# Two-layer graph kernel: the last two blocks of every chunk of groups 3 to 8 multiplied as high and low parts

### What does this kernel compute?

```python
h = relu(layernorm(x))                       # x: 6144 x 128, adj: 6144 x 6144, float32
xn = layernorm(h) * g_in + b_in
gate = argmax(xn @ Wn + bn + gumbel(u))      # 0 or 1 for each row
view2 = (adj * gate[:, None] * gate[None, :]) @ xn
f = sigmoid(concat([xn, view2]) @ Wg + bg)
x = x + layernorm(f * (xn @ W1 + b1) + (1 - f) * (view2 @ W2 + b2) + h)
h = relu(layernorm(x))
H = h @ W.T + b                              # a masked softmax over adj weighs the rows of H
x = x + softmax(where(adj > 0, leaky_relu(adj * s + adj * r.T), -9e15)) @ H
```

### What was edited?

The test for a split chunk loses its parity: every chunk from 36 to 107 is split, so 72 instead of 36. The high and low parts of `gated` are now made for all 12 pieces of four tiles. The two buffers for the parts of `adj` stay two, so GpSimd now waits for the chunk two before the one that it splits, where it waited for the one four before.

```diff
-            GS = NC // 2 * SB * D
+            GS = NC * SB * D
...
         def is_split(q):
-            return QS <= q < QX and q % 2 == 1
+            return QS <= q < QX
 
         def split_nth(q):
-            return (q - QS) // 2
+            return q - QS
...
             def split_gated(m):
 
-                n = 2 * m + 1
+                n = m
                 here, late = slice(m * SB, (m + 1) * SB), slice((n + 1) * CB - SB, (n + 1) * CB)
                 pool.wait_ge(*piece_vec.at(n, "gated"))
                 pool.tensor_copy(gated_hi[:, here, :], gated[:, late, :]).then_inc(gated_split.sem, 1)
...
                 pool.wait_ge(chunk_full[q % RINGS], 16 * (q // RINGS + 1))
                 if k >= SPLITS:
-                    pool.wait_ge(chunk_summed, q - 2 * SPLITS + 1)
+                    pool.wait_ge(chunk_summed, q - SPLITS + 1)
                 pool.tensor_copy(hi, late).then_inc(adj_split.sem, 1)
                 pool.wait_ge(adj_split.sem, adj_split.at(k, "hi"))
                 pool.tensor_tensor(lo, late, hi.bitcast(F32), ALU.subtract).then_inc(adj_split.sem, 1)
 
-            for m in range(NC // 2):
+            for m in range(NC):
                 split_gated(m)
             for q in range(QX):
                 if is_split(q):
                     split_adj(q)
-            pool.wait_ge(adj_split.sem, adj_split.all((QX - QS) // 2))
+            pool.wait_ge(adj_split.sem, adj_split.all(QX - QS))
...
                         if late == 0:
-                            pe.wait_ge(gated_split.sem, gated_split.at(c // 2, "lo"))
+                            pe.wait_ge(gated_split.sem, gated_split.at(c, "lo"))
                             pe.wait_ge(adj_split.sem, adj_split.at(k, "lo"))
-                        b, cols = c // 2 * SB + late, slice(late * PW, (late + 1) * PW)
+                        b, cols = c * SB + late, slice(late * PW, (late + 1) * PW)
```

### What did one profiled run look like?

One profiled execution on the slowest core, in us unless ns is written; L12 is line 12 of the kernel. 1 busy time (PEld: TensorE's weight loads), 2 busy tenths in 40 slices (PEclk: granted clock), 3 DMA queues, 4 the chain that ended last, 5 costly groups with the idle time before them and its releaser, 6 DMA issues.

```text
span 1484.5 us, 24998 instructions
## 1 busy us (share of the span) xinstructions
PE 1435.9 (97%) x8921; PEld 1118.3 (75%) x9013; DVE 1200.3 (81%) x1671; ACT 983.7 (66%) x1113; POOL 432.7 (29%) x239
## 2 busy tenths in 40 slices
PE   6999999999999999789999999999999999999999
PEld 3555555555554444689999999999999999999998
DVE  5666456455554678899999999999999999999991
ACT  3333211111110233789999999999999999999996
POOL 0000044544441100033333333333333333333330
PEclk9999999999999999899999999999999999999999
DMA  7999898888889988445555555555555555555500
GB/s 255 297 296 315 287 353 320 325 316 325 314 323 365 396 336 319 178 142 184 178 177 177 177 180 181 187 187 179 182 185 180 183 188 184 178 177 177 183 19 8
DMA packets 114388, 338.19 MB, mean 228 GB/s; under 512 B 9632, under 2 KB 58784, under 8 KB 89760
## 3 DMA queue, kind: packets, MB, share of 16 engines
q1 hardware_dynamic: 82656, 312.37, 60.7%
q10 hardware_dynamic: 31680, 25.17, 5.1%
HBM read 321.77 MB, written 15.73 MB: 227 GB/s over the span
## 4 chain that ended last, share of the span: by engine, by line
PE 85%; DVE 6%; ACT 6%; issue 3%; ACTq 0%; DMA 0%; DVEq 0%
PE psum L1054 34%; PE psum L915 25%; PE psum L1042 13%; ACT probT L734 3%; PE psum L989 2%; PE psum L997 1%; PE psum L928 1%; PE psum L1029 1%; PE psum L913 1%; PE psum L911 1%; PE psum L912 1%; ACT scratch L590 1%; DVE moments L1139 1%; DVE scratch L1282 1%; PE psum L947 1%
## 5 line engine op out<-in xcount | busy, mean ns | idle before, releaser
L1054 PEld LDWEIGHTS psum<-feats,probT 128*128 128x128 f32 x4416 | 514.3, 192 | 41.2 <-ACT probT L734 28.5
L1054 PE MATMUL psum<-feats,probT 128*128 128x128 f32 x4416 | 527.6, 276 | 6.3 <-ACT probT L734 1.4
L915 PE MATMUL psum<-ring_mem,gated 128*128 128x512 f32 x1008 | 450.1, 594 | 0.9 <-DVE gated L1272 0.9
L915 PEld LDWEIGHTS psum<-ring_mem,gated 128*128 128x128 f32 x1008 | 190.0, 191 | 207.1 <-issue 201.6
L734 ACT ACTIVATE probT<-psum 128x1024 f32<-128x1024 f32 x288 | 288.2, 1016 | 19.3 <-PE psum L1042 8.0
L524 POOL TENSOR_SCALAR mask<-stage 128x1024 uint8<-128x1024 f32 x46 | 127.4, 2769 | 376.8 <-DVE lows L1458 376.8
L524 POOL TENSOR_SCALAR mask<-early 128x1024 uint8<-128x1024 f32 x44 | 121.8, 2769 | 254.6 <-DVE lows L1458 254.6
L1042 PE MATMUL psum<-ident,stage 128*128 128x128 f32 x1152 | 141.8, 273 | 0.4 <-ACT stage L725 0.4
L725 ACT ACTIVATE stage<-stage,lows 128x3072 f32<-128x3072 f32 x48 | 137.0, 2854 | 0.0
L1042 PEld LDWEIGHTS psum<-ident,stage 128*128 128x128 f32 x1152 | 128.0, 141 | 6.7 <-issue 5.6
L1042 PE MATMUL psum<-ident,early 128*128 128x128 f32 x1056 | 129.9, 273 | 0.0
(11 more groups left out here) (142 smaller groups left out, 1702.7 us busy)
## 6 DMA issues: line engine op xcount, KB each, us to landing
ring_mem<-in_adj_cols_dram SPq DMA_DIRECT2D x144, 1024.0 KB, 6.6
early<-in_adj_dram SPq DMA_DIRECT2D x72, 512.0 KB, 4.2
stage<-in_adj_dram SPq DMA_DIRECT2D x72, 512.0 KB, 4.2
early<-in_adj_dram SPq DMA_DIRECT2D x24, 1024.0 KB, 4.8
stage<-in_adj_dram SPq DMA_DIRECT2D x24, 1024.0 KB, 4.8
early<-in_adj_dram SPq DMA_DIRECT2D x48, 256.0 KB, 2.8
stage<-in_adj_dram SPq DMA_DIRECT2D x48, 256.0 KB, 2.8
scratch<-carry ACTq DMA_DIRECT2D x12, 768.0 KB, 6.2
```

The lines of the kernel that those rows point to most:

```text
L915: mm = pe.matmul(acc0[g % 3], gated[:, c * CB + j, :], slot0[:, j, :], start=c == 0 and j == 0, stop=stop)
L1054: mm = pe.matmul(acc1[j % 2], probT[u % 2][:, t * P:(t + 1) * P], feats[:, blk, :], start=blk == 0, stop=blk == NT - 1)
```

### How long did it take before?

| | |
|---|---|
| time, median of 3 | 1486.6 us (1486.54 to 1487.79) |
| profiled execution: time, span | 1486.28 us, 1484.5 us |
| TensorE matmul busy | 1435.9 us (97%) |
| VectorE busy | 1200.3 us (81%) |
| ScalarE busy | 983.7 us (66%) |
| GpSimd busy | 432.7 us (29%) |
| from 200 to 440 us: TensorE busy, in each 40 us | 40.00 us |
| the same stretch: GpSimd busy, in each 40 us | 17.46 to 20.20 us |
| the same stretch: DMA share, rate | 0.88 to 0.89, 323 to 331 GB/s |
| from 480 to 520 us: DMA share, rate | 1.02, 397 GB/s |

### What did the forecast say?

TensorE bounded the kernel before; GpSimd would set the changed pace. Split chunks ending at 448.7 us instead of 451.8 gain 3.1 us, less 1 us for two buffers: 1484.5 us predicted, range 1480.5 to 1489.5.

### What happened to the run time?

Run time went up by 5.7%.

The changed kernel takes 1572.4 us (median of 4, 1568.14 to 1579.68) against 1487.19 us of the kernel before (median of 4, 1486.54 to 1490.67): 1.0569 times as long, 95% interval 1.0539 to 1.0599. The profiled execution took 1568.73 us, its span is 1566.9 us, 82.4 us longer than before.

A forecast was written before the change was run, and what follows sets the result against it.

The forecast's parts named there:

- the matmuls bound the stretch: In the split-chunk stretch: TensorE bounds the kernel before the change, its chain of waits there being nothing but matmuls.
- 72 shorter blocks would save 11.7 us: TensorE's queue, chunks 36 to 107: three-part blocks take 0.70 us against 0.858 plain, so 72 save 11.7 us.
- GpSimd would set the pace at 3.64 us a chunk: Split chunks: GpSimd's copy and subtraction take 3.64 us, longer than TensorE's 3.51 us, so TensorE waits at line 911.
- The step that failed: Slower case, split chunks: VectorE and GpSimd slow each other, 3.75 us a split, 8 us more; slower by over 0.2%: 0.18.
- what follows the last split chunk (107) would move as a whole: After chunk 107: everything moves forward as a whole, with the 3.1 us gain less 1 us for two buffers.

### Why was the prediction wrong?

**Main cause.** GpSimd's doubled work made VectorE's operations wait for GpSimd's instructions, and the epilogue that VectorE computes between two sets of TensorE's matmuls came too late: TensorE stood before the transposes of `h1`, the epilogue's last result, for 60.8 us in seven waits of up to 8.8 us, and worked at 1.2 GHz instead of 2.4 for 3.6 to 5.6 us after each. With GpSimd's added work alone, its results read by nobody, the kernel took 1570.6 us, against 1572.4 us with the change and 1487.6 us before. With the added three-part products but without GpSimd's added work (the even chunks took the parts of the odd chunk before them, so it is another sum) it took 1478.4 us.

**The prediction held that the matmuls bound the stretch and that 72 shorter blocks would save 11.7 us: right in itself.** With GpSimd at its old load, 70 more blocks in three parts brought the last split block forward from 451.1 to 440.0 us, 11.1 us. In the changed kernel it was worth nothing, since the stretch was no longer bound by matmuls.

**It held that GpSimd would set the pace at 3.64 us a chunk: wrong for the stretch, right only for the four or five chunks ahead of each wait.** There GpSimd's copies are 3.42 us apart (350.41, 353.82 and 357.24 us), where VectorE's normalisation came second each time, and up to 4.20 us (338.59 to 342.79 us), where an operation of VectorE had come first; TensorE needs 3.11 us. Over the stretch the distance was (528.9 - 182.8) / 71 = 4.87 us, and most of the idle time in that was GpSimd waiting for TensorE. A third buffer took TensorE's recorded waits for GpSimd's parts from 7.7 to 0.9 us, but its waits for the epilogue from 60.8 to 73.7 us, and the kernel took 1567.6 us.

**The step that failed** is the one that let VectorE and GpSimd slow each other, but counted it on GpSimd alone: 3.75 us to split a chunk, and 1492 us for the kernel, which lay beyond its own range. What VectorE loses, and that TensorE waits for VectorE, stood in the sum at nothing; it was 60.8 us of waits and about 16 us at the lower clock. The numbers of before show the opposite balance. The copy's slowest was 1541 ns against 1039, half a microsecond more, while line 1324 on VectorE already had a mean of 1059 ns from 190 to 480 us, against 0.68 us where GpSimd was idle (at 373.90 us). A short instruction that comes second to a long one pays up to the long one's length. And the next question was not asked: who waits for VectorE? The trace of before had the answer in the time from the end of the second normalisation (line 1339) to the first transpose (line 937), 389.88 to 395.09 us in the epilogue that began at 368.38 us. In the seven epilogues from 186 to 453 us it was 0.7 to 6.8 us, 4.4 us on average. So much was left to VectorE, and no more, before TensorE would reach line 937 and stand. (ScalarE's wait for the transposes, 51.0 us in the seven or 7.3 us each, is longer, as VectorE's last steps and the transposes themselves fall into it.)

**The sum that was there to be made.** One epilogue, from the first operation on line 1305 to the end of the second normalisation, took 21.5 us before (368.38 to 389.88 us) and 35.0 us after (332.58 to 367.57 us). TensorE was ready for the transposes at 359.05 us, 26.5 us after the start; 35.0 - 26.5 = 8.5 us is the wait that the profile shows. Seven such waits are 60.8 us, and half of the 32.5 us of work at the lower clock is about 16 us. The waits for GpSimd's parts are 7.7 us by the profile, but more by TensorE's pace: ahead of each wait, line 911 comes 4.05, 4.20, 3.42, 3.42 and 3.42 us after the chunk before, or 4.04, 3.87, 3.42 and 3.42 us, where without GpSimd's added work it comes every 3.11 us. That is 19 us in the seven groups; the rest of it hides under the modelled ends of the matmuls. Against it stand 11.7 us of work less: 84 us, and 83 us were measured.

**It held that what follows the last split chunk (107) would move as a whole: right**, but it moved back. The last split block began 83.0 us later and the span is 82.4 us longer.

### What carries over to other kernels?

Before giving more work to an engine that is idle for half of the time, ask whose instructions it blocks and who waits for those. An engine off the critical path has a reserve, to be read in the profile as the time by which its results are there before the in-order queue of the bounding engine comes to them; here it was 0.7 to 6.8 us, 4.4 on average, in each 36 us. The recorded wait of an engine behind it is no measure of it, as other steps fall into that wait. When it is used up, every further microsecond stops the whole queue, and on TensorE the stop was paid again here, at the lower clock. A run with the added load and without its use, and one with the use and without the load, separate such a cause in two steps.

### What did the runs show of the hardware?

- An operation of VectorE with two inputs in SBUF that started 0.03 us after a 2.35 us subtraction of GpSimd took 2.86 us, and 0.69 us alone. In the same run an operation with an operand in PSUM and the statistics with one input took what they took before (343 and 282 ns).
- The blocking is mutual: GpSimd's copy took 1.50 us instead of 1.04 where VectorE had come first.
- The source of GpSimd's operands made no difference to it. With GpSimd reading resident data (`gated`) for every second chunk, the operation that began 0.04 us after a subtraction of resident data took 2.87 us, and the six that began 0.03 us after a subtraction of ring data took 2.85 to 2.86 us.
- A wait of 8.6 us on TensorE cost about 2.8 us more through the granted clock, which fell to 1.2 GHz during the wait and stayed there for the first 5.6 us of work after it. With only the copies of the even chunks added to GpSimd's work, without their subtractions, waits of at most 2.5 us were followed by 1.2 GHz as well (a granted clock of 0.96 in each 40 us that held one). The Trainium skill, "TensorE: Matmul & The Clock Gate", section "What's actually happening", has the same two levels of 2.4 and 1.2 GHz.
